# Spreading the category row over the partitions: a TensorE product in place of a repeated transfer

### What is the reference?

```python
def cond(x, cat_ids, W, b):                     # x 128x128x512, W 64x512x512
    return jnp.einsum('bsd,bdh->bsh', x, W[cat_ids]) + b[cat_ids][:, None, :]

def ffn(x, weight):                             # weight 512x512
    w_scale = jnp.mean(jnp.abs(weight)) + EPS
    w_quant = jnp.clip(jnp.round(weight / w_scale), -1.0, 1.0)
    a_scale = jnp.max(jnp.abs(x), axis=-1, keepdims=True) + EPS
    a_quant = jnp.round(jnp.clip(x / a_scale * 127.0, -128.0, 127.0))
    return jnp.einsum('bsi,oi->bso', a_quant, w_quant) * (w_scale * a_scale / 127.0)

out = x + ffn(cond(x, itok_B_0_63, L0_cond_W, L0_cond_b), L0_ffn_weight)
```

### Which lines change?

One transfer brings the 128 categories, 512 bytes, to one partition. VectorE takes element 0's category from there, and writes the clamped row as bf16 (whole numbers up to 63). TensorE multiplies a row of 128 ones by that row: a product with one contracted element, whose result in PSUM is the row of categories on each of 128 partitions. VectorE's first two key instructions read it from PSUM. The product stands in TensorE's program ahead of the 20 products on zeros. GpSimd sets the row of ones before its other constants. The counts that wait on the constants go up by one.

```diff
@@ tiles and semaphores @@
-        cat_row_i = sb("cat_row_i", [P, B], I32)
+        cats_i = sb("cats_i", [1, B], I32)
+        cats_bf = sb("cats_bf", [1, B], BF16)
+        ones_bf = sb("ones_bf", [1, P], BF16)
...
-        cat_row = sb("cat_row", [P, B])
...
-        first_cat_i = sb("first_cat_i", [1, 1], I32)
@@ block.sync @@
-            sp.dma_start(first_cat_i[:, :], itok[0:1].rearrange("(a b) -> a b", a=1)).then_inc(first_cat_loaded, 16)
-            sp.dma_start(cat_row_i[:, :], itok.rearrange("(a b) -> a b", a=1).to_broadcast([P, B])).then_inc(cat_row_loaded, 16)
-
+            sp.dma_start(cats_i[:, :], itok.rearrange("(a b) -> a b", a=1)).then_inc(cats_loaded, 16)
             sp.dma_start(xT_raw[:, 0, :], x_t[0, :, :]).then_inc(xT_loaded[0], 16)
             sp.dma_start(cat_col_i[:, :], itok.rearrange("(p a) -> p a", a=1)).then_inc(cat_col_loaded, 16)
@@ block.gpsimd @@
+            pool.memset(ones_bf[:, :], 1.0).then_inc(consts_done, 1)
             pool.memset(zeros[:, :], 0.0).then_inc(consts_done, 1)
...
-            pool.wait_ge(consts_done, 4)
+            pool.wait_ge(consts_done, 5)
@@ block.vector @@
-            dve.wait_ge(first_cat_loaded, 16)
-            dve.tensor_scalar(first_cat[:, :], first_cat_i[:, :], 0.0, float(C - 1), ALU.max, ALU.min).then_inc(first_there, 1)
-            dve.wait_ge(cat_row_loaded, 16)
-            begin(dve.tensor_scalar(cat_row[:, :], cat_row_i[:, :], 0.0, float(C - 1), ALU.max, ALU.min))
-            dve.wait_ge(consts_done, 5)
-            done()
-
+            dve.wait_ge(cats_loaded, 16)
+            dve.tensor_scalar(first_cat[:, :], cats_i[:, 0:1], 0.0, float(C - 1), ALU.max, ALU.min).then_inc(first_there, 1)
+            dve.tensor_scalar(cats_bf[:, :], cats_i[:, :], 0.0, float(C - 1), ALU.max, ALU.min).then_inc(cats_there, 1)
+            cat_row = aT_ps[0][:, 0:B]
+            dve.wait_ge(cats_spread, 1)
+            dve.wait_ge(consts_done, 6)
             begin(dve.scalar_tensor_tensor(key_base[:, :], cat_row[:, :], float(B), free_index[:, :], ALU.mult, ALU.add))
             begin(dve.tensor_scalar(key_ahead[:, :], cat_row[:, :], cat_row[:, 0:1], -float(2 * C * B), ALU.is_equal, ALU.mult))
             done()
@@ block.tensor @@
-            pe.wait_ge(consts_done, 1)
+            pe.wait_ge(consts_done, 2)
             for n in range(1, COND_BANKS - 1):
                 open_bank(n)
+            pe.wait_ge(cats_there, 1)
+            pe.matmul(aT_ps[0][:, 0:B], ones_bf[:, :], cats_bf[:, :], start=True, stop=True).then_inc(cats_spread, 1)
             for _ in range(BUSY):
                 pe.matmul(cond_ps[0][:, :], zeros[:, 0:P], zeros[:, :], start=True, stop=True)
             pe.wait_ge(placed, 1)
```

More of the change, by code:

```diff
@@ L120, in adaln_ffn @@
         last_halves = (y_ps[(B - 1) % PS_RING], cond_ps[0])
-        cat_row_loaded = sem("cat_row_loaded")
+        cats_loaded = sem("cats_loaded")
         cat_col_loaded = sem("cat_col_loaded")
@@ L134, in adaln_ffn @@
         start_dve = sem("start_dve")
-        first_cat_loaded = sem("first_cat_loaded")
+        cats_there = sem("cats_there")
+        cats_spread = sem("cats_spread")
         first_there = sem("first_there")
@@ L415, in split_high @@
                     act.sem_inc(w_hi_done, PIECES)
-            act.wait_ge(consts_done, 1)
+            act.wait_ge(consts_done, 2)
             act.activation(marks[:, 0:1], zeros[:, 0:1], ACT.Abs)
@@ L426, in _ @@
                 w0_high(k)
-            act.wait_ge(consts_done, 7)
+            act.wait_ge(consts_done, 8)
             act.wait_ge(elements_mm_done, 1)
@@ L556, in _ @@
             dve.wait_ge(table_mm_done, 1)
-            dve.wait_ge(consts_done, 6)
+            dve.wait_ge(consts_done, 7)
             dve.tensor_copy(table[:, 0:B, 0:CAT_COLUMNS],
@@ L686, in a_transpose @@
                 if first and n == 0:
-                    pe.wait_ge(consts_done, 5)
+                    pe.wait_ge(consts_done, 6)
                 if not first or n >= PS_RING:
@@ L724, in body @@
                     pe.wait_ge(ffn_summed, 1)
-                    pe.wait_ge(consts_done, 8)
+                    pe.wait_ge(consts_done, 9)
                     pe.matmul(y_ps[0][:, 8:9], ones[:, :], ffn_sum[:, :], start=True, stop=True).then_inc(ffn_sum_mm_done, 1)
```

### What did one profiled run look like?

How to read it: one execution, slowest core, us unless ns; L and a number is a source line. 1 busy time by engine, 2 the same in 40 slices (tenths; PEclk the granted TensorE clock), 3 DMA queues, 4 the chain that set the end, 5 groups by cost and what they waited for, 6 DMA issues and landing times. The chain is left out here.

```text
span 502.8 us, 13149 instructions
## 1 busy us (share of the span) xinstructions
PE 490.8 (98%) x2215; PEld 359.4 (71%) x2216; DVE 369.0 (73%) x653; ACT 335.1 (67%) x503; POOL 304.2 (60%) x398
## 2 busy tenths in 40 slices
PE   7889999999999999999999999999999999999996
PEld 2667777777777776777777776777777677777774
DVE  5668686487966797988766879865988587566844
ACT  3667765677667667768656686766768667467642
POOL 7686575565765755765755656565655665665650
PEclk9999999999999999999999999999999999999999
DMA  6779998999989999999999899999999999799953
GB/s 229 259 231 413 412 319 298 361 379 372 391 283 392 379 410 414 409 383 404 349 303 357 299 406 411 405 314 325 413 381 394 368 365 351 252 365 338 317 165 126
DMA packets 71874, 172.75 MB, mean 344 GB/s; under 512 B 8114, under 2 KB 8498, under 8 KB 71730
## 3 DMA queue, kind: packets, MB, share of 16 engines
q1 hardware_dynamic: 54002, 140.07, 76.1%
q10 hardware_dynamic: 17856, 32.51, 17.3%
HBM read 139.00 MB, written 33.55 MB: 343 GB/s over the span
## 5 line engine op out<-in xcount | busy, mean ns | idle before, releaser
L355 POOL TENSOR_TENSOR sb_xT_lo<-sb_xT_raw,sb_xT_hi 128x512 fp32r<-128x512 f32 x128 | 190.6, 1489 | 167.7 <-PE ps_cond L718 166.6
L716 PE MATMUL ps_cond<-sb_w_hi,sb_xT_hi 128*128 (+1 forms) x512 | 224.7, 439 | 3.5 <-POOL sb_xT_lo L355 1.6
L718 PE MATMUL ps_cond<-sb_w_hi,sb_xT_lo 128*128 (+1 forms) x512 | 201.3, 393 | 0.0
L717 PE MATMUL ps_cond<-sb_w_lo,sb_xT_hi 128*128 (+1 forms) x512 | 199.4, 390 | 0.0
L613 DVE TENSOR_REDUCE sb_absmax<-ps_cond 128x1 f32<-128x512 f32 x128 | 87.9, 686 | 110.3 <-PE ps_cond L718 106.4
L567 DVE TENSOR_TENSOR sb_w_lo<-sb_w_raw,sb_w_hi x106 | 143.6, 1393 | 0.0
L400 ACT ACTIVATE ps_cond<-sb_w_raw 128x512 f32 x127 | 75.7, 596 | 88.1 <-issue 56.9
L680 PE MATMUL ps_y<-sb_ffnT,sb_aT 128*128 128x512 bf16 x508 | 130.1, 379 | 1.0 <-ACT sb_aT L467 0.9
L486 ACT ACTIVATE sb_a_rounded<-ps_cond,sb_a_inv 128x512 int8<-128x512 f32 x128 | 87.7, 685 | 52.1 <-DVE sb_a_inv L619 51.7
L716 PEld LDWEIGHTS ps_cond<-sb_w_hi,sb_xT_hi 128*128 128x128 f32 x512 | 96.3, 188 | 36.2 <-issue 6.7
L718 PEld LDWEIGHTS ps_cond<-sb_w_hi,sb_xT_lo 128*128 128x128 f32 x512 | 96.0, 188 | 22.4
(11 more groups left out here) (83 smaller groups left out, 47.4 us busy)
## 6 DMA issues: line engine op xcount, KB each, us to landing
sb_w_raw<-cond_wb SPq DMA_DIRECT2D x53, 768.0 KB, 7.5
sb_xT_raw<-x_t SPq DMA_DIRECT2D x128, 256.0 KB, 5.7
sb_x_rows<-x SPq DMA_DIRECT2D x128, 256.0 KB, 5.8
out<-sb_x_rows ACTq DMA_DIRECT2D x124, 256.0 KB, 5.7
sb_w_raw<-cond_wb SPq DMA_DIRECT2D x53, 512.0 KB, 5.6
sb_w_raw<-cond_wb SPq DMA_DIRECT2D x5, 256.0 KB, 4.3
sb_ffn_raw<-ffn_t SPq DMA_DIRECT2D x1, 1024.0 KB, 5.6
out<-sb_x_rows SPq DMA_DIRECT2D x3, 256.0 KB, 2.3
```

The source lines that it names most:

```text
L355: pool.tensor_tensor(xT_lo[:, m, :], xT_raw[:, m, :], xT_hi[:, m, :].bitcast(F32), ALU.subtract).then_inc(x_lo_done, 1)
L716: pe.matmul(ps_cond, x_hi_k, w_hi_k, start=(start and k == 0), stop=False, skip_group_check=True)
L717: pe.matmul(ps_cond, x_hi_k, w_lo_k, start=False, stop=False, skip_group_check=True)
L718: last_mm = pe.matmul(ps_cond, x_lo_k, w_hi_k, start=False, stop=(k == KD - 1), skip_group_check=True)
```

### What were the times without the change?

| | |
|---|---|
| time, median of 3 | 504.2 us (503.44 to 505.55) |
| profiled execution, its time | 504.57 us |
| its span | 502.8 us |
| TensorE busy | 490.8 us, 98% |
| VectorE busy | 369.0 us, 73% |
| ScalarE busy | 335.1 us, 67% |
| GpSimd busy | 304.2 us, 60% |
| moved by DMA | 172.75 MB, mean 344 GB/s |
| granted TensorE clock, mean | 0.999 |

### What happened to the run time?

The kernel needs nearly the same time, 0.41% less.

| | before | after |
|---|---|---|
| time, median of 10 | 504.44 us (503.44 to 506.22) | 502.70 us (501.40 to 503.10) |
| ratio of the times | | 0.9959, 95% interval 0.9944 to 0.9973 |
| profiled execution, its time | 504.57 us | 502.72 us |
| its span | 502.8 us | 501.0 us |
| TensorE busy | 490.8 us | 491.2 us |

The change is a small gain: 1.74 us by the medians, and by the interval of the ratio 1.4 to 2.8 us.

What follows compares the result with a forecast made beforehand. Past its start the kernel was taken as bound by TensorE, so a start 1.6 to 1.7 us earlier should reach the end nearly whole: 504.2 - 1.6 = 502.6 us, between 501.3 and 504.4.

Steps and rivals of the forecast that it cites:

- The sort starts earlier: At the start, VectorE's keys begin near 3.0 instead of about 4.8 us, 1.8 us earlier.
- The zeros are the new limit: On TensorE at the start, the 20 zero products end near 9.2 us; first real product about 11.1 instead of 12.76.
- The shift reaches the end: From TensorE's first real product to the kernel's end, a start shift of 1.6 to 1.7 us arrives nearly whole.
- The few tenths of loss behind the start: TensorE's 1.6 us of waits for GpSimd's low input part; a few tenths lost if transfers come forward less.
- Traffic: The sum has no term for the repeated transfer's own traffic, only for the wait on its landing.
- The feared side: Input and shared-weight transfers, about 2 us earlier, delay the first weight matrix; GpSimd waits outgrow the gain: 505.0 us.

### Why was the prediction right?

**The main cause.** The kernel is 1.74 us faster (502.70 against 504.44 us, ratio 0.9959, 0.9944 to 0.9973) because VectorE's sort no longer waits until 4.44 us for the repeated transfer, so that TensorE's first real product starts 1.6 us earlier, at 11.17 in place of 12.76 us, and TensorE, busy for 98% of the span, passes that on: its last products start 1.83 us earlier. When eight more products on zeros held the first real product back by 1.38 us, with the sort, the first weights and the traffic as in the changed kernel, the last products came 1.34 us later and the ratio was 0.999 (0.997 to 1.001). The transfers of the next inputs came 1.02 us later with it; in the changed kernel they were no earlier than before the change (11.32 against 11.18 us), so the gain is not theirs.

**The sort starts earlier: held.** It was to start near 3.0 us by a clamp, two handoffs and a small product; it starts at 2.79 us. Clamps, product and handoffs together take 0.74 us, and they replace a wait to 4.44 us. The clamp (0.27 us, for 0.15) and the product (0.28 us, for 0.22) were sized a little low, the handoffs, for which the forecast of 3.0 us leaves some 0.6 us, too high.

**The zeros are the new limit: held, though the size was partly luck.** The prediction let the 20 products on zeros end near 9.2 us, the product behind them start at 9.4 and the first real product at 11.1. The first trace has 9.39, 9.48 and 11.17. Two more traces of the same kernel have the first real product at 10.73 and 10.63, since the same 20 products took 6.71, 6.28 and 6.18 us. With 14 of them it started at 9.72 us.

**The shift reaches the end: held for this shift, not for a larger one.** With 14 products on zeros the first real product came 1.45 us earlier still and the last products only 0.14 us, at a ratio of 0.9953. The two later traces of the unaltered changed kernel say the same: 0.44 and 0.54 us earlier at the first real product, 0.06 us later and 0.33 us earlier at the last. With ScalarE's copies of the order table brought forward as well, the ratio was 0.9944, no better than the unaltered changed kernel's 0.9947 on the same chip. Two things stand in the way in these traces. TensorE waits for other engines before 30 us; in the run with the copies forward it waited 4.0 us in all for GpSimd's low parts of the input. And in both these runs, and in the two later traces of the changed kernel, TensorE's granted clock fell to 0.50 for some 3 us behind such waits (with 14 products on zeros from 23 to 26 us), which it did not in the changed kernel's first trace. No run took either away.

**The few tenths of loss behind the start: neither shown nor refuted.** The prediction looked for them in TensorE's wait for GpSimd's low parts, 1.6 us in the kernel before. In three traces of the changed kernel it was 2.3, 0.7 and 1.4 us.

**Traffic: rightly left out of the sum.** Put back into the changed kernel, into a tile that nobody reads, the 64 KB repeated transfer cost nothing that shows (ratios 0.9962 and 0.9969, beside 0.9967 without it on the chip of the second), though the sort was also 2 us shorter with it and the 20 products on zeros about 1 us, which may hide some tenths. The feared side, that earlier transfers of the input and the shared weight hold up the first weights, came in part. ScalarE got the first quarter of these at 5.58 in place of 7.12 us, but the last at 9.5 in place of 9.3 us; and the shared weight, issued 2.1 us earlier, took 7.3 us in place of 5.6 to land, so that it was there only some 0.4 us earlier. The time shows that this did not eat the gain; no run shows why not.

**What the prediction did not see.** The sort's own length changed, from 6.07 to 4.95 us, since other instructions of VectorE now stand beside GpSimd's; the zeros hid that gain. In the kernel before with its first two transfers exchanged, the sort was shorter still (4.71 us), and that made up most of its earlier start (1.75 us at the first real product, for 0.39 at the keys). And the TensorE product is not what the gain hangs on. With the transfer reading 128 real rows in place of one row 128 times, and issued first, the kernel before reached 0.9965, with no spreading product. Exchanging its first two transfers alone gave 0.9973. Two things stay open: why reading one place 128 times is slower (VectorE started 1.25 us later than with real rows), and which of the waits, collisions and clock falls before 30 us would have to go first for a start before 11 us to pay.

### What carries over to other kernels?

Where one engine is busy to the end, look for what its first real instruction waits for, since a tenth won there can be a tenth at the end, and then for the next limits: here the first 1.6 us counted in full, and of the next 1.4 us hardly anything was left. Before you reroute a late small transfer through another engine, try its place in the queue and what it reads: exchanging two lines and having the host lay the rows out in HBM gave the same here (0.9965 together, 0.9973 and 0.9972 each alone). Products on zeros that fill a wait belong to that wait: when it went, they became the limit of the start (TensorE busy with them until 9.39 us, the sort done at 7.90), and when six of them were cut with the wait still there, the granted clock fell to 0.50 in the trace. An instruction's place beside another engine's can be worth as much as the wait one set out to remove: read such lengths (here a sort of 4.71 to 6.07 us) before crediting an edit with its time. Read a wait in more than one trace before calling it grown.

### What did the runs show of the hardware?

- A 64 KB transfer in 128 rows of 512 bytes let its reader start 1.98 us after its issue from 128 different rows (1.21 to 3.19 us), and 3.23 us from one row read 128 times (1.21 to 4.44). Two more traces of the repeated one have 3.19 us (0.79 to 3.98) and 3.96 us (1.21 to 5.17), one more of the different rows 2.05 us (0.79 to 2.84).
- TensorE without work for 2.27 us, behind 14 products on zeros, came back at a granted clock of 0.50 (1.2 GHz) until about 16 us; its first real product came 1.3 us later than in the kernel before. The clock also fell behind shorter waits: in four traces (the changed kernel's second and third, the one with 14 zeros, and the kernel before with the different rows first) it was 0.50 from about 23 to 26 us, after a wait of 1.29 to 1.36 us before the first transpose and one of 0.5 us behind it, while in four others it stayed at 1.00 behind 1.15 to 1.36 us. Products were then 0.43 us apart, not 0.23.
- The same 20 products on zeros, from a start at 2.67 or 2.68 us, took 6.71, 6.28, 6.18, 5.49 and 5.35 us in five traces. In the first of these their weight loads followed each other every 0.43 us up to 7.29 us, although the profile gives the granted clock as 1.00 there. A granted clock read in the first microseconds should be held against the spacing of the products.
- VectorE and GpSimd hold each other up. VectorE's 128x128 comparison into bf16 took 0.28 us where it met no GpSimd instruction under way, and 1.03 to 1.38 us beside GpSimd's subtraction of two tiles, ending 0.08 to 0.09 us behind it (10.74 against 10.65 us, 6.41 against 6.32, 9.00 against 8.91); GpSimd's scale of 128 numbers took 3.35 us in place of 0.27 beside two long VectorE instructions. The Trainium skill ("SBUF — State Buffer", SBUF: two separate sides) has the two engines share one pair of ports, which a GpSimd instruction or one of certain kinds of VectorE instruction holds to its end while the other is blocked; these ends agree with it.
- Reading the category row from PSUM cost VectorE little: its first key instruction took 0.29 us, as from SBUF, the second 0.35 in place of 0.28 us.
